# First attention of a hybrid layer: heads on 64 rows in pairs, the causal mask added on TensorE, two-input steps for the negated maximum

**Trace summary.** The page is one execution under the profiler, slowest core; times in us unless marked ns, Lnnn a source line. Parts: engine busy times, 40 slices in busy tenths (PEclk is TensorE's granted clock), DMA queues, the critical chain, the costliest instruction groups (busy, mean ns, idle before and its releaser), DMA issues.

```text
span 510.5 us, 8723 instructions; the slowest of 8 cores (499.4 to 510.5 us)
## 1 busy us (share of the span) xinstructions
PE 449.6 (88%) x2980; PEld 246.8 (48%) x2980; DVE 347.7 (68%) x1131; ACT 266.2 (52%) x421; POOL 83.8 (16%) x113
## 2 busy tenths in 40 slices
PE   1765868999999999999999999989989987988787
PEld 1431212333333333333332348779868864555487
DVE  4686978999998989999993143643544566683233
ACT  3572314467676757667677753621544344475132
POOL 9400120050412414050402112000000000000000
PEclk9995778999999999999999999989989996997569
DMA  7223200102020201102000000000000000000000
GB/s 225 39 93 113 60 23 0 41 22 61 10 73 4 62 21 42 43 23 60 3 2 2 1 1 1 1 0 1 0 2 1 1 1 0 1 2 3 0 1 21
DMA packets 16603, 13.57 MB, mean 27 GB/s; under 512 B 3888, under 2 KB 15152, under 8 KB 16560
## 3 DMA queue, kind: packets, MB, share of 16 engines
q1 hardware_dynamic: 15248, 12.56, 8.4%
q10 hardware_dynamic: 1312, 0.46, 0.4%
HBM read 10.46 MB, written 2.36 MB: 25 GB/s over the span
## 4 chain that ended last, share of the span: by engine, by line
PE 64%; DVE 18%; issue 8%; ACT 6%; DMA 4%; SPq 1%; ACTq 0%; DVEq 0%
PE PS L1511 16%; PE PS L1426 12%; PE PS L1393 9%; PE PS L1410 9%; DVE mx L1012 5%; DVE masked L1006 3%; PE PS L1584 2%; PE PS L1680 2%; PE PS L1434 2%; DMA w_qkv_a<-in_w_qkv_a 2%; PE PS L1614 2%; PE PS L1477 2%; PE PS L1660 2%; DVE neg_m L1031 1%; DVE mx_b L1182 1%
## 5 line engine op out<-in xcount | busy, mean ns | idle before, releaser
L732 ACT ACTIVATE work<-PS 128x1024 f32<-128x1024 f32 (+1 forms) x192 | 146.9, 812 | 85.0 <-PE PS L1410 83.8
L1006 DVE CUSTOM_DVE_ANT_0 masked<-PS,mask_wide 128x128 bf16<-128x128 f32 (+3 forms) x256 | 112.9, 485 | 14.9 <-PE PS L1393 13.3
L1393 PE MATMUL PS<-KT,QT 96*128 96x512 bf16 (+3 forms) x384 | 110.4, 346 | 8.7 <-DVE mx L1012 3.5
L1410 PE MATMUL PS<-QT,KT 128*128 128x512 bf16 (+3 forms) x384 | 93.0, 333 | 3.4 <-ACT work L732 1.8
L1012 DVE TENSOR_REDUCE mx<-PS 128x1 f32<-128x512 f32 x128 | 83.1, 684 | 8.1 <-PE PS L1393 7.1
L1426 PE MATMUL PS<-work,V 128*32 128x512 f32 (+3 forms) x768 | 82.9, 505 | 0.6 <-POOL work L622 0.2
L622 POOL TENSOR_SCALAR_AFFINE_SELECT work<-work 128x512 f32<-128x512 f32 x64 | 40.6, 635 | 220.9 <-ACT work L732 220.9
L1393 PEld LDWEIGHTS PS<-KT,QT 96*128 96x128 bf16 x384 | 32.1, 99 | 90.1 <-DVE mx L1006 39.3
L1410 PEld LDWEIGHTS PS<-QT,KT 128*128 128x128 bf16 x384 | 35.2, 99 | 31.3 <-ACT work L732 7.0
L1105 DVE TENSOR_TENSOR h_sb<-gate_sb,PS 128x512 f32<-128x512 f32 (+1 forms) x24 | 14.3, 598 | 34.7 <-ACT gate_sb L763 34.7
L763 ACT ACTIVATE gate_sb<-PS 128x512 f32<-128x512 f32 (+1 forms) x24 | 12.6, 527 | 47.9 <-PE PS L1511 47.9
(11 more groups left out here) (159 smaller groups left out, 632.0 us busy)
## 6 DMA issues: line engine op xcount, KB each, us to landing
scratch_a<-attn_mem SPq DMA_DIRECT2D x4, 512.0 KB, 4.0
w_piece<-in_w_gate_up SPq DMA_DIRECT2D x8, 256.0 KB, 2.7
QT<-scratch_a SPq DMA_DIRECT2D x16, 96.0 KB
x<-in_x SPq DMA_DIRECT2D x2, 512.0 KB, 6.7
QT<-scratch_a SPq DMA_DIRECT2D x16, 64.0 KB
w_piece<-in_w_down SPq DMA_DIRECT2D x4, 256.0 KB, 2.7
w_qkv_b<-in_w_qkv_b SPq DMA_DIRECT2D x1, 768.0 KB, 6.6
QT<-scratch_a SPq DMA_DIRECT2D x16, 32.0 KB
```

Source lines behind the costliest of these rows:

```text
L732: nc.scalar.activation(PT[:, step % 3, 2 * half:2 * half + 2, off:NT], PS[:, 2 * half:2 * half + 2, off:NT], ACT.Exp, scale=SCALE_A).then_ ...
L1006: last = nc.vector.tensor_tensor_reduce(out=masked[:, (len(UNITS) * g + n) % 2, x0 * w:(x0 + 1) * w], in0=PS[:, bank, x0 * w:(x0 + 1) * w] ...
L1393: last = nc.tensor.matmul(dst, QT[0:MAX_ROW, g % 3, i // CHUNK, h, i % CHUNK * P:(i % CHUNK + 1) * P], KT[0:MAX_ROW, g, k0:k0 + w], start= ...
L1410: last = nc.tensor.matmul(PS[:, h, off:NT], KT[:, g, j * P:(j + 1) * P], QT[:, g % 3, c, h, off:NT], start=True, stop=True)
```

**Starting point.**

| what | value |
|---|---|
| profiled execution, span of its slowest core | 510.5 us |
| other cores | 499.4 to 501.9 us |
| PE busy | 449.6 us, 88% |
| DVE busy | 347.7 us, 68% |
| ACT busy | 266.2 us, 52% |
| L1393, S matmuls (x384) | 110.4 us, mean 346 ns |
| L1410, T matmuls (x384) | 93.0 us, mean 333 ns |
| L1006, masked maximum on DVE (x256) | 112.9 us, mean 485 ns |
| L1012, plain maximum on DVE (x128) | 83.1 us, mean 684 ns |
| L1031, first negation on DVE (x16) | median 175 ns, longest 1114 ns |
| start of the four 128-column S matmuls in two groups | 185.49 and 214.20 us |

**Reference program.**

```python
x = x + attn_a(layernorm(x))      # B=2, N=1024, D=256: 32 heads of 8, 8 key/value heads, rope, causal
x = x + ffn(layernorm(x))         # 256 -> 2 x 1024 -> 256, silu(gate) * up
x = x + attn_b(layernorm(x))      # 16 heads of 16, causal, biases
x = x + ffn(layernorm(x))

# attn_a, the part that the change touches
scores = einsum('bhqd,bhkd->bhqk', q, k) / sqrt(8)     # 4 query heads share one key head
scores = where(causal, scores, -inf)
weight = softmax(scores)
out = einsum('bhqk,bhkd->bhqd', weight, v)
```

**Modification.** Queries of two heads lie in the lower and two in the upper 64 rows, with the keys in both halves; scores use 48 rows and transposed scores 51 rows of a half, where they used 96 and 128 rows. Each load of queries, keys and maxima becomes two, one for each half. S units hold one or two heads of the same half. On a diagonal block the mask is added by two 64-row matmuls into the scores' PSUM bank, and VectorE takes the maximum of all units by a plain reduction. Two one-input steps of the negation become two-input steps with a tile of zeros. Tables of the mask are filled by GpSimd at the start.

```diff
-MAX_ROW = 96
+MAX_ROW = 48
+ROWS_A = 64
 Q_RUNS_A = [(0, 3, 0), (0, 2, 3 * DA), (0, 1, 5 * DA)]
 K_RUNS_A = [(0, 3, 0), (1, 2, 3 * DA), (2, 1, 5 * DA)]
-LOADS_A = len(Q_RUNS_A) + len(K_RUNS_A)
+LOADS_A = 2 * (len(Q_RUNS_A) + len(K_RUNS_A))
...
-            n = NT // w if w != 3 * P else 1
-            units += [(i, full, list(range(h, h + n)), full * NT, w) for h in range(0, HG, n)]
+            units += [(i, full, [b, b + 2], full * NT, w) for b in range(2)]
...
+        zero_m = sb("zero_m", [P, 2, HG // 2 * CHUNK])
+        neg_rest = sb("neg_rest", [P, 2, HG // 2 * CHUNK])
+        neg_m = sb("neg_m", [P, 2, PARTS, HG // 2 * CHUNK], BF16)
+        mask_pick = sb("mask_pick", [P, 2, P], BF16)
+        mask_tri = sb("mask_tri", [P, 2, P], BF16)
...
-                    src = scratch_a[g * HG * ROW_A:(g + 1) * HG * ROW_A, :].rearrange("(h r) t -> r h t", h=HG)
+                    src = scratch_a[g * HG * ROW_A:(g + 1) * HG * ROW_A, :].rearrange("(a b r) t -> r b a t", a=2, b=2)
                     head = (HEADS_A + g) * ROW_A
                     for c in chunks:
                         done = aa.early if g + c == 0 else A_LOADED[g % 3]
                         t = slice(c * NT, (c + 1) * NT)
-                        for part, n, row in Q_RUNS_A:
-                            sp.dma_start(QT[row:row + n * DA, g % 3, c, :, :],
-                                         src[part * DA:(part + n) * DA, :, t]).then_inc(done, 16)
-                        for part, n, row in K_RUNS_A:
-
-                            sp.dma_start(KT[row:row + n * DA, g, t],
-                                         scratch_a[head + part * DA:head + (part + 1) * DA, t].unsqueeze(0)
-                                         .broadcast_to([n, DA, NT])).then_inc(done, 16)
+                        for b in range(2):
+                            for part, n, row in Q_RUNS_A:
+                                row += b * ROWS_A
+                                sp.dma_start(QT[row:row + n * DA, g % 3, c, :, :],
+                                             src[part * DA:(part + n) * DA, b, :, t]).then_inc(done, 16)
+                            for part, n, row in K_RUNS_A:
+                                row += b * ROWS_A
+                                sp.dma_start(KT[row:row + n * DA, g, t],
+                                             scratch_a[head + part * DA:head + (part + 1) * DA, t].unsqueeze(0)
+                                             .broadcast_to([n, DA, NT])).then_inc(done, 16)
 
                 def load_max(g, c):
 
                     sp.wait_ge(s.mT_copied, CHUNKS * g + c + 1)
-                    sp.dma_start(QT[MAX_ROW:MAX_ROW + PARTS, g % 3, c, :, :].rearrange("r h t -> r (h t)"),
-                                 mT[:, :]).then_inc(s.m_loaded, 16)
+                    n = PARTS * HG // 2 * CHUNK
+                    for b in range(2):
+                        row = b * ROWS_A + MAX_ROW
+                        sp.dma_start(QT[row:row + PARTS, g % 3, c, :, :].rearrange("r a t -> r (a t)"),
+                                     mT[b * n:(b + 1) * n, :]).then_inc(s.m_loaded, 16)
...
+            nc.gpsimd.memset(mask_pick[:, :, :].rearrange("p a q -> p (a q)").bitcast(F32), 0.0).then_inc(s_in.tables, 1)
+            nc.gpsimd.memset(mask_tri[:, 0, ROWS_A:P], NEG).then_inc(s_in.tables, 1)
+            nc.gpsimd.memset(mask_tri[:, 1, 0:ROWS_A], 0.0).then_inc(s_in.tables, 1)
+            pool.wait_ge(s_in.wide, 2)
+            tables = 3
+            for b in range(2):
+                rows = slice(b * ROWS_A, (b + 1) * ROWS_A)
+                pool.wait_ge(s_in.tables, tables)
+                for half in range(2):
+                    cols = slice(half * ROWS_A, (half + 1) * ROWS_A)
+                    nc.gpsimd.tensor_copy(mask_tri[rows, half, cols], mask_wide[rows, rows]).then_inc(s_in.tables, 1)
+                    nc.gpsimd.tensor_copy(mask_pick[rows, half, cols], ident[rows, rows]).then_inc(s_in.tables, 1)
+                tables += 4
+            pool.wait_ge(s_in.tables, tables)
...
-                    if k0 + w == (i + 1) * P:
-
-                        for x0, h in enumerate(heads):
-                            wait(dve, s.s_reduced, len(UNITS) * g + n - 1)
-                            last = nc.vector.tensor_tensor_reduce(
-                                out=masked[:, (len(UNITS) * g + n) % 2, x0 * w:(x0 + 1) * w], in0=PS[:, bank, x0 * w:(x0 + 1) * w], in1=mask_wide[:, NT - w:],
-                                scale=1.0, scalar=NEG, op0=ALU.add, op1=ALU.max,
-                                accum_out=mx[:, c + half if c else 0, i % CHUNK, h:h + 1])
-                        last.then_inc(s.s_reduced, 1)
-                        return
-                    nc.vector.tensor_reduce(mx[:, c + half if c else 0, i % CHUNK, heads[0]:heads[-1] + 1],
+                    at = heads[0] % 2 * (HG // 2) + heads[0] // 2
+                    nc.vector.tensor_reduce(mx[:, c + half if c else 0, at:at + len(heads), i % CHUNK],
...
-                    nc.vector.tensor_scalar(neg_m[:, 0, :, :], m, -1.0, None, ALU.mult).then_inc(s.neg_step, 1)
+                    nc.vector.tensor_tensor(neg_m[:, :, 0, :], zero_m[:, :, :], m, ALU.subtract).then_inc(s.neg_step, 1)
                     yield
                     wait(dve, s.neg_step, 2 * n + 1)
-                    nc.vector.scalar_tensor_tensor(out=neg_rest[:, :, :], in0=m, scalar=-1.0, in1=neg_m[:, 0, :, :],
+                    nc.vector.scalar_tensor_tensor(out=neg_rest[:, :, :], in0=m, scalar=-1.0, in1=neg_m[:, :, 0, :],
                                                    op0=ALU.mult, op1=ALU.subtract).then_inc(s.negated, 1)
                     yield
                     wait(dve, s.negated, n + 1)
-                    nc.vector.tensor_copy(neg_m[:, 1, :, :], neg_rest[:, :, :]).then_inc(s.neg_step, 1)
+                    nc.vector.tensor_tensor(neg_m[:, :, 1, :], neg_rest[:, :, :], zero_m[:, :, :],
+                                            ALU.add).then_inc(s.neg_step, 1)
...
+                def add_mask(bank, b, n, w):
+
+                    rows = slice(b * ROWS_A, (b + 1) * ROWS_A)
+                    for half in range(2):
+                        last = nc.tensor.matmul(
+                            PS[:, bank, 0:n * w].rearrange("p (x k) -> p x k", k=w)[:, :, w - P:w], mask_pick[rows, half, :],
+                            mask_tri[rows, half, :].unsqueeze(1).broadcast_to([ROWS_A, n, P]),
+                            start=False, stop=(half == 1))
+                    return last
...
+                    rows = slice(heads[0] % 2 * ROWS_A, heads[0] % 2 * ROWS_A + MAX_ROW)
+                    diagonal = k0 + w == (i + 1) * P
+                    before = w - P if diagonal else w
                     for x0, h in enumerate(heads):
-                        dst = PS[:, bank, x0 * w:(x0 + 1) * w]
-                        last = nc.tensor.matmul(dst, QT[0:MAX_ROW, g % 3, i // CHUNK, h, i % CHUNK * P:(i % CHUNK + 1) * P],
-                                                KT[0:MAX_ROW, g, k0:k0 + w], start=True, stop=True)
+                        if before:
+                            last = nc.tensor.matmul(PS[:, bank, x0 * w:x0 * w + before],
+                                                    QT[rows, g % 3, i // CHUNK, h // 2, i % CHUNK * P:(i % CHUNK + 1) * P],
+                                                    KT[rows, g, k0:k0 + before], start=True, stop=True)
+                    if diagonal:
+                        for x0, h in enumerate(heads):
+                            nc.tensor.matmul(PS[:, bank, x0 * w + before:(x0 + 1) * w],
+                                             QT[rows, g % 3, i // CHUNK, h // 2, i % CHUNK * P:(i % CHUNK + 1) * P],
+                                             KT[rows, g, k0 + before:k0 + w], start=(x0 == 0), stop=False)
+                        last = add_mask(bank, heads[0] % 2, len(heads), w)
...
-                        last = nc.tensor.matmul(PS[:, h, off:NT], KT[:, g, j * P:(j + 1) * P],
-                                                QT[:, g % 3, c, h, off:NT],
+                        rows = slice(h % 2 * ROWS_A, h % 2 * ROWS_A + MAX_ROW + PARTS)
+                        last = nc.tensor.matmul(PS[:, h, off:NT], KT[rows, g, j * P:(j + 1) * P],
+                                                QT[rows, g % 3, c, half, off:NT],
```

More of the change, by code:

```diff
@@ L315, in hybrid_layer @@
         masked = sb("masked", [P, 2, NT], BF16)
-        mx = sb("mx", [P, CHUNKS + 1, CHUNK, HG])
-        neg_rest = sb("neg_rest", [P, HG, CHUNK])
-        neg_m = sb("neg_m", [P, PARTS, HG, CHUNK], BF16)
+        mx = sb("mx", [P, CHUNKS + 1, HG, CHUNK])
+        zero_m = sb("zero_m", [P, 2, HG // 2 * CHUNK])
[3 more added lines that the diff above has]
+        mask_tri = sb("mask_tri", [P, 2, P], BF16)
         mT = sb("mT", [PARTS * HG * CHUNK, P], BF16)
@@ L340, in hybrid_layer @@
             w_out_a = in_ctx.enter_context(nc.sbuf_tensor("w_out_a", [P, KC, DIM], F32))
```

(43 more changed lines are left out.)

**Outcome.** The edit cost 11.5% of the run time.

The change makes the kernel slower: 564.8 us (563.1 to 565.9) against 507.3 us beside it, a ratio of 1.115 with an interval of 1.110 to 1.121. The forecast was 519 us, between 500 and 536.

What follows compares the result with a forecast made beforehand. In the first attention, nearly full TensorE and VectorE would gain, but doubled loads on SyncE's queue would make TensorE wait: 508.7 + 12 (six groups) + 5.5 (start) - 7.5 (first and last groups) = 519 us, between 500 and 536.

Steps and rivals of the forecast that it cites:

- 13.5 us of issue: SyncE's queue in the first attention: a group's 24 loads take 13.5 us to issue, where 12 took 6.8.
- a wait of TensorE of 5.5 us in six groups: First attention: the queue needs 19 us against 13.4 us of work, so TensorE stands some 5.5 us a group.
- a group becomes 25.5 us by itself: First attention: shorter TensorE and VectorE work alone would bring a group of four heads from 28.7 to about 25.5 us.
- saving of 3.2 us a group: First attention: a group falls from 28.7 to about 25.5 us before any wait for loads is added.
- forecast at 31 us: A first-attention group with its wait: 25.5 + 5.5 = 31 us, 2 longer, +12 over about six groups.
- 3.4 us a group off TensorE: Overlapping 64-row pairs: transposed scores about 7.7 to 3.9 us, plain ones about 2 less, mask matmuls some 2.5 more.
- took two off: VectorE in each group: about 0.7 us less through fewer reductions and 1.3 through the two-input steps.
- The two-input steps of the negation: VectorE in each group of the first attention: two-input steps were to save 1.3 us.
- The later start: At the start, doubled loads, 3.4 us each for two chunks, delay the first exponentials by about 5.5 us.
- The first groups: First groups of the first attention: forecast to save 2 us.
- The last groups: Last groups of the first attention, with nothing left to load: forecast to save 5.5 us.

**Why the prediction was wrong.**

**The main cause was seen; the saving beside it did not come.** The kernel became 57 us slower, most of it because a group's loads take twice as many issues on one queue, and they begin too late for the next group's first scores. The old layout with nothing but its loads split took 555.4 and 556.2 us, 47 us more than the kernel before beside it. Moving the loads of the changed kernel earlier in the queue's order, with all 24 of them kept, brought it to 519.2 us. The forecast had this mechanism and its size: 13.5 us of issue and a wait of TensorE of 5.5 us in six groups. Measured were 13.9 us in one group and 35.4 us in six waits (39.0 us on the page, less 3.6 at the start), 5.9 us each. From the issue of the weight piece before the loads (242.40) to the point where TensorE ran out of work (253.36) there were 11.0 us; the forecast had 11.4, and the kernel before has 12.2.

On issuing, the Trainium skill, page "DMA: Bandwidth & Descriptors", section "Issuing engines are not separate DMA queues", says that a sequencer's time to initiate a transfer "is usually small relative to the DMA itself". For a row of small loads the trace differs: the last load of keys took 0.63 us to issue and 1.7 us more to land, but the issues follow one another, so that 13.9 us of issue stand before a single 1.7 us of landing, and the measurement decides.

**The step that failed: "a group becomes 25.5 us by itself".** That saving of 3.2 us a group was subtracted before the wait was added. With the doubled loads moved earlier, so that no wait was left, a group took 28.8 us in the new layout and 28.7 us in the old one, and the kernels 519.2 and 516.8 us. A group with its wait was forecast at 31 us and took 36.8: 28.7 as before, 5.9 of wait, and a rest of 2.2 that goes with the slow stretch after each wait. Of the 5.8 us missing in the forecast, 3.2 are the saving that did not come. Three parts of the failed step:

- TensorE's pairs did overlap, though not all of them. The forecast took 3.4 us a group off TensorE: transposed scores 3.9 and plain ones 2 less, mask matmuls 2.5 more. Two 512-column transposed scores ended 0.39 us after their start, one after the other 0.60 us. Both forms stand in the changed kernel's timeline; in the kernel before there is only the second:

```profile
212.58 0.39 PE L1445 MATMUL PS<-QT,KT 51*128 51x512 bf16 x2
212.80 0.38 PE L1420 MATMUL PS<-KT,QT 48*128 48x512 bf16 x1
212.81 0.59 PE L1445 MATMUL PS<-QT,KT 51*128 51x512 bf16 x2
```

```profile
211.03 0.60 PE L1410 MATMUL PS<-QT,KT 128*128 128x512 bf16 x2
```

  With moved loads TensorE was busy 94.3 of 100 us between 150 and 250 us, where it had been busy 98.4: 27.1 us of a group in place of 28.2. When the reductions were halved as well it fell to about 25.3 us of a group on core 2 (an estimate, 95.1% of 26.6), so most of its saving was there, and was hidden behind VectorE.

- What they freed did not shorten the group, as VectorE was nearly as full. Between 150 and 250 us VectorE was busy 92.5 of 100 us before and 89.0 of 100 us in the changed kernel with moved loads, 26.6 and 25.6 us of a group: one microsecond less, where the forecast took two off and let VectorE fill the rest. Its idle time grew instead. These are the stretches, the kernel before first (its stretch from 150 to 200 us has VectorE busy 46.18), then the changed kernel with moved loads; VectorE's is the third of the busy times:

```profile
200.00:250.00 50.00, 49.31 (x348) 18.49 (x350) 46.36 (x163) 34.14 (x47) 13.14 (x19) 1.00 0.13 38
```

```profile
150.00:200.00 50.00, 47.24 (x465) 19.01 (x459) 45.25 (x94) 34.13 (x48) 15.11 (x21) 1.00 0.16 47
200.00:250.00 50.00, 47.04 (x472) 19.05 (x470) 43.77 (x91) 33.58 (x50) 16.23 (x23) 0.98 0.15 38
```

  The share of the chain held by the reductions of the maxima rose from 16.2% in the old layout to 36.8%, both with moved loads. Halving the reductions took 11 us off the changed kernel with moved loads, to 507.5 us, until the loads were the limit again.
- The two-input steps of the negation saved nothing, where 1.3 us a group were forecast. The four steps together took 1.36 us before (0.57, 0.17, 0.45, 0.16) and 1.41 us after with moved loads (0.29, 0.45, 0.44, 0.23), as means of their rows between 150 and 250 us. There are two such sets a group. The long ones end with an instruction of GpSimd in both forms. First the kernel before, whose step with one input lasts until 196.39 and GpSimd's until 196.37; then the changed kernel with moved loads, whose step with two inputs lasts until 180.68 and GpSimd's until 180.66:

```profile
195.10 1.27 POOL L612 TENSOR_TENSOR w_low<-w_piece,w_high 128x512 fp32r<-128x512 f32 x1
195.28 1.11 DVE L1031 TENSOR_SCALAR neg_m<-mx 128x16 bf16<-128x16 f32 x1
```

```profile
179.39 1.27 POOL L635 TENSOR_TENSOR w_low<-w_piece,w_high 128x512 fp32r<-128x512 f32 x1
...
180.02 0.66 DVE L1049 SCALAR_TENSOR_TENSOR neg_rest<-mx,neg_m 128x16 f32<-128x16 f32 x1
```

The Trainium skill, page "SBUF — State Buffer", section "SBUF: two separate sides", states that the port pair shared by VectorE and GpSimd is an exclusive lock, taken also by VectorE instructions with two inputs in SBUF against a GpSimd instruction that reads SBUF. By that rule two-input steps are held as one-input steps are, and the trace agrees: the second step, which has two inputs in both kernels, took 0.66 us beside GpSimd and 0.17 us alone.

**After each wait the clock has to come back.** The forecast had no such term. These are stretches of the changed kernel around the end of a wait at 223.5 us, with the granted clock in the third column from the end:

```profile
222.00:224.00 2.00, 0.47 (x6) 0.43 (x8) 0.00 (x0) 0.00 (x0) 0.00 (x0) 0.50 0.07 20
224.00:226.00 2.00, 2.00 (x16) 0.48 (x12) 0.92 (x4) 0.81 (x1) 0.28 (x1) 0.50 0.00 0
226.00:228.00 2.00, 1.72 (x24) 0.93 (x20) 0.74 (x3) 0.44 (x1) 0.35 (x1) 0.83 0.00 0
228.00:230.00 2.00, 2.00 (x24) 0.92 (x28) 2.00 (x7) 0.65 (x3) 0.64 (x1) 1.00 0.00 0
```

TensorE had stood for 5.8 us when the wait ended. For some 3 us it then works at 0.50, its level of 1.2 GHz, and VectorE, with nothing prepared, is busy 0.92 of 2 us. From a group's first scores to the next weight piece it took 18.9 us (223.53 to 242.40), where the kernel before took 16.5 (185.49 to 202.03). How much of these 2.4 us is the clock and how much the empty VectorE, no run separates.

**The ends.** The later start was forecast as 5.5 us and was 4.3. The first groups were forecast to save 2 us and lost 12.3, of which 4.1 are a wait for loads. The other 8.2 are not divided by any run: in the same stretch the old layout lost 11.2 us with its loads doubled in place and 1.8 with them moved earlier, and the new layout still lost 8.5 with them moved, at the lower granted clock that the last section shows. The last groups were forecast to save 5.5 us and saved 0.7. The sum is then 4.3 + 12.3 + 0.4 + 40.5 - 0.7 = 56.8 us.

**What to carry to other kernels.**

When a change splits operands into halves, count the issues of its loads against the time between the event that lets them begin and the first consumer, before counting what the engines gain; here it was 13.9 us of issue in a place of about 9 (from 203.25 to 214.20 us before the change, less 1.7 for the landing). The order in the queue may be a cheaper cure than fewer transfers: the same 24 issues behind another wait took 45.6 us off. Where two engines are both over 90% busy, as here (98 and 93 of 100 us), don't book the saving on one of them until the other has been shown to be able to follow.

**What was not expected of the hardware.**

The issue of a load does not shrink with its size, but it grows with the shape of its pattern. Three loads of queries with four heads took 1.44 us, three with two heads 1.43 us, and three with two heads and both chunks, twice the data of the latter, 2.19 us.

TensorE's granted clock was lower in the new layout in the first groups, at a busy share that was not lower (in part because the same matmuls take longer at the lower clock). Stretches from 80 to 110 us of the kernel before, of the old layout and of the new layout, the last two with doubled loads moved earlier, each on the slowest core:

```profile
80.00:110.00 30.00, 27.00 (x174) 9.22 (x173) 28.37 (x99) 16.41 (x23) 4.80 (x7) 0.99 0.06 18
```

```profile
80.00:110.00 30.00, 26.36 (x139) 8.98 (x138) 25.93 (x96) 12.89 (x16) 1.27 (x2) 0.85 0.10 28
```

```profile
80.00:110.00 30.00, 28.73 (x173) 10.83 (x172) 21.66 (x43) 11.11 (x13) 0.63 (x1) 0.50 0.11 30
```

TensorE is busy 28.7 of 30 us at a clock of 0.50, its level of 1.2 GHz, in the stretch in which the old layout had 0.85. Over the eight cores it was 0.50 to 0.76 in the new layout and 0.85 to 0.94 in the old one. The matmuls of the scores there use 48, 51 and 64 rows where they used 96 and 128, and over a whole execution the changed kernel with 12 joined loads a group had a lower clock still without its mask matmuls (0.863 to 0.893 against 0.887 to 0.927). From the first group's first maxima to the second group's last the new layout took 63.2 us and the old one 56.5 at equal loads. That fewer rows or less work at a time cause the lower clock is an inference; no run changed the rows alone.
